# A GNN layer's node stage: next sources issued inside an accumulation, four product buffers, one scalar unit moved to GpSimd and one vector component to TensorE

## The chip, the cores and the metric

The kernel runs on one core of one Trainium2 chip. The metric is the device time of one execution in microseconds (us), the median of the runs. The core's engines are called as in the profile: PE (TensorE, matmuls), PEld (its weight loads), DVE (VectorE), ACT (ScalarE), POOL (GpSimd) and SP (the engine that issues most DMAs).

## The reference

50,000 nodes with 160 features (64 scalars, 32 vectors of 3 components), 50,000 edges. Each row is normalised and clipped at zero; messages along the edges are summed into `agg` per target node; then each node is updated from its own features `h = [xs, xv]` and its sums `agg = [a0, a1]`:

```python
xs, xv = h[:, :64], h[:, 64:].reshape(n, 32, 3)
a0, a1 = agg[:, :64], agg[:, 64:].reshape(n, 32, 3)
u0 = (einsum('nu,nv,uvw->nw', xs, a0, Wu_ss) * INV64
      + einsum('nui,nvi,uvw->nw', xv, a1, Wu_vv) * (INV_SQRT3 * INV32))
u1 = (einsum('nu,nvi,uvw->nwi', xs, a1, Wu_sv) + einsum('nui,nv,uvw->nwi', xv, a0, Wu_vs)) * INV_SQRT2048
u0 = u0 + xs @ Lu_s * INV8
u1 = u1 + einsum('nui,uw->nwi', xv, Lu_v) * INV_SQRT32
out = x + h + concat([u0, u1.reshape(n, 96)])
```

## The kernel before

The program has an edge stage (to about 1,660 us of the span) and a node stage. Only the node stage is touched. It works through 100 tiles of T = 500 nodes, features on the partitions, nodes on the free axis. All three `einsum`s over pairs of features are done as elementwise products of 500 columns a unit, followed by fp32 matmuls of 500 columns that sum over the partitions. PSUM has two accumulators, U0 and U1, and `ring`, six banks used in three pairs that hold one factor of a product.

A tile is four groups. In each, DVE makes in this order, every one a `product`: two `vv` chunks (vector times vector, into `VP[k % 2]`, the first with two of the three components, the second with the third), one `ss` chunk (two scalar units, into a buffer `P`), and two `svs` chunks (scalar times vector, both ways, 3,000 columns, into `P`; three buffers P0 to P2 turn). That is 20 chunks, numbered 0 to 19: group i begins at chunk 5 i.

- ACT fills the ring banks for `vv` and `ss` (`fill`); PE fills them for `svs` with full-width matmuls from `s_a` and `s_b` (`sources(t, u, i, last)`, eight matmul passes pairwise side by side for the two `svs` chunks of group i). `sources(i)` waits until DVE has made the first `vv` chunk of group i, since the bank of the second `svs` is that chunk's.
- POOL makes the scalar units that DVE doesn't (`products`): 12 products G of two units each, g0 to g11, into the buffers `G[g % NB]`, NB = 3. It waits on `taken_g` until PE has taken the last product in that buffer: `last_use`. It also adds the three components of `VP` in place (`add_components`, v0 to v3), in two additions (lines 933, 937) for k = 0 and 1 and in one (line 930) for k = 2 and 3, which stand in `TWO_PARTS`. For those PE takes the third component by itself (w2, w3). Lastly POOL issues the DMA that adds the finished rows to `out`. Its order in a tile is the list `order_g`; x is the DMA.
- PE takes what was made in a written order: chunk by chunk, and after chunk n what `G_AFTER`, `W_AFTER` and `V_AFTER` name. A G, an `ss` chunk, a w or a v is four matmuls of 32 output columns that go side by side through the four 32-column quarters of the array. An `svs` chunk is 2 sides of three such matmuls, in the first three quarters; the fourth quarter has a "rider": one of the four matmuls of v0, v1, v2 or w3 (`RIDERS`) behind each side (`ride`). v0 rides on chunks 3 and 4, v1 on 8 and 9, v2 on 13 and 14. The others (w2, v3) stand alone. Each fp32 matmul is two passes.
- At a tile's end ACT copies U0 and U1 out; PE's next tile begins with `sources(0)`, then turns the old tile's result (`back`), then g0, chunk 2, g1, chunks 3 and 4, `sources(1)`, the linear part (`lin`), and so on. The transposes of the next tile's sums (`turn_sums`) follow chunk 7.

Every engine runs its own list in order, so a wait holds all that stands behind it.

Of the kernel before, what the change touches and what calls it, by code (L numbers as in the profile page):

```python
# [8 lines left out]
ALU = mybir.AluOpType  # L9
# [3 lines left out]
S, V, C3 = 64, 32, 3  # L13
# [3 lines left out]
T = R * SUB  # L17
# [14 lines left out]
KW = V // 4  # L32


SS_SIZES = (2, 2, 2, 2)
SS_DVE = sum(SS_SIZES)
KS_G = SS_DVE // JS
JG = 2
# [626 lines left out]
def nodes(nc, ctx, NT, agg_t, out_t, hs_rows, hv_rows, bs, bv, ident, w_ss, w_vv, w_u, sum_w, lin,  # L665
# [12 lines left out]
    s_b = [sb(f"s_b{u}", [128, T]) for u in range(2)]  # L678
    s_more = sb("s_more", [128, KS - 1, T])
    v_ba = [sb(f"v_ba{u}", [128, 1 + JV, C3, T]) for u in range(2)]  # L680
    v_more = sb("v_more", [128, KV - 1, C3, T])
    NP = 3
    P = [sb(f"P{r}", [128, 2 * C3, T]) for r in range(NP)]
    VP = [sb(f"VP{r}", [128, C3, JV, T]) for r in range(2)]
    NB = 3
    G = [sb(f"G{r}", [128, JG, T]) for r in range(NB)]
    u0 = sb("u0", [128, T])
    u1 = sb("u1", [128, T])
# [20 lines left out]
    made_g = sem("made_g")  # L709
# [67 lines left out]
    NG = len(chunks_g)  # L777


    order_g = ["g", "g", "v", "g", "g", "g", "x", "v", "g", "g", "g", "v", "g", "g", "g", "v", "g"]  # L780

    G_AFTER = [1, 2, 5, 6, 7, 9, 10, 12, 13, 14, 16, 18]
    V_AFTER = [3, 8, 13, 19]
    TWO_PARTS = [2, 3]
    W_AFTER = {2: 11, 3: 18}

# [21 lines left out]
        return max(m for m, (k, j0) in enumerate(chunks_g) if k == n)  # L810

    TURN = 7
    DOUBLE = {13: [0], 14: [1, 2], 18: [3], 19: [4]}
    TAKE_SUMS = 10
    FINISH, LIN = 5, 1

# [92 lines left out]
    @block.gpsimd  # L909
    def _(pool):  # L910
        last_use = [max([m for m in range(g) if m % NB == g % NB], default=None) for g in range(NG)]
        last_use = [max(m for m in range(NG) if m % NB == g % NB) - NG if m is None else m
                    for g, m in enumerate(last_use)]

        def products(t, u, g):
            k, j0 = chunks_g[g]
            pool.wait_ge(s_more_in[k - 1], t * 32 + 32)
            if g == 0:
                pool.wait_ge(h_ready, (t + 1) * COPIES)
            if not (is0(t) and g < NB):  # L920
                pool.wait_ge(taken_g, t * NG + last_use[g] + 1)
            nc.gpsimd.tensor_tensor(  # L922
                G[g % NB][:, :, :], s_a[u][:, j0:j0 + JG, :],
                s_more[:, k - 1, :].unsqueeze(1).broadcast_to((128, JG, T)), ALU.mult).then_inc(made_g, 1)

        def add_components(t, k):
            vp = VP[k % 2]
            pool.wait_ge(made, t * NCH + vv_at[k] + 1)
            if k in TWO_PARTS:
                nc.gpsimd.tensor_tensor(vp[:, 0, :, :], vp[:, 0, :, :], vp[:, 1, :, :], ALU.add)\  # L930
                    .then_inc(added_v, 1)
                return
            nc.gpsimd.tensor_tensor(vp[:, 0, :, :], vp[:, 0, :, :], vp[:, 1, :, :], ALU.add)\  # L933
                .then_inc(half_added, 1)
            whole = [q for q in range(KV) if q not in TWO_PARTS]
            pool.wait_ge(half_added, t * len(whole) + whole.index(k) + 1)
            nc.gpsimd.tensor_tensor(vp[:, 0, :, :], vp[:, 0, :, :], vp[:, 2, :, :], ALU.add)\  # L937
                .then_inc(added_v, 1)

        def add_to_out(t, u):  # L940
            pool.wait_ge(out_made, t + 1)
            pool.sem_inc(passed_pool, 1)
            pool.dma_start(out_t[t], Y[u][:, :, :], accum_op=ALU.add).then_inc(stored[u], 16)

        def body(t, u, last):
            for i, what in enumerate(order_g):
                n = order_g[:i].count(what)
                if what == "g":
                    products(t, u, n)
                elif what == "v":  # L950
                    add_components(t, n)
                elif not is0(t):
                    add_to_out(t - 1, 1 - u)

        tiles(pool, body)
        add_to_out(NT - 1, (NT - 1) % 2)
        for u in range(2):
            pool.wait_ge(stored[u], 8 * NT)
# [127 lines left out]
    def _(pe):  # L1086
# [10 lines left out]
        def sources(t, u, i, last):  # L1097

            pe.wait_ge(made, t * NCH + vv_first[i] + 1)
            if i == 1 and not is0(t):  # L1100
                pe.wait_ge(out_made, t)
            if i == 2 and not last:
                pe.wait_ge(st_ready, t + 2)
            for k, n in ((2 * i, even_at[i]), (2 * i + 1, odd_at[i])):
                first = bank_range[n][0]
                for side, frm in enumerate((s_a[u][0:S, 0, :], s_b[u][S:2 * S, :])):
                    nc.tensor.matmul(ring[:, first + side, 0:T], w_u[S * side:S * side + S, 128 * k:128 * k + 128],  # L1107
                                     frm, start=True, stop=True).then_inc(source_ready, 1)
# [16 lines left out]
        stops = {g: max(n for n, st in enumerate(plan) if g in groups(st[0])) for g in range(2 + C3)}  # L1125
        starts = {g: min(n for n, st in enumerate(plan) if g in groups(st[0])) for g in range(2 + C3)}

        def accumulate(t, at, u, p):
            kind, k, c = plan[at]

            def add(g, w, moving, begin, end):
                to = U1[V * (g - 2):V * (g - 2) + V, 0:T]
                return nc.tensor.matmul(to, w, moving, start=(at == starts[g] and begin),  # L1133
                                        stop=(at == stops[g] and end))

            if kind == "lin":

                for half in range(2):
                    nc.tensor.matmul(U0[V * half:V * half + V, 0:T], lin[0:S, V * half:V * half + V],  # L1139
                                     s_a[u][0:S, 0, :], start=False, stop=False)  # L1140
                for c in range(C3):
                    ins = nc.tensor.matmul(U1[V * c:V * c + V, 0:T], lin[S:128, 0:V], v_ba[u][S:128, 1, c, :],
                                           start=False, stop=False)
            elif kind in ("ss", "ss_g", "vv", "vv2"):
                size = {"ss": ss_size.get(plan[at]), "ss_g": JG, "vv": JV, "vv2": JV}[kind]
                for m in range(size):
                    w = w_vv[:, m * KV + k, :] if kind in ("vv", "vv2") else w_ss[:, (c + m) * KS + k, :]
                    for half in range(2):
                        to = U0[S * (m % 2) + V * half:S * (m % 2) + V * half + V, 0:T]
                        ins = nc.tensor.matmul(to, w[:, V * half:V * half + V], p[:, m, :],  # L1150
                                               start=(at == starts[m % 2] and m < 2),
                                               stop=(at == stops[m % 2] and m >= size - 2))
            else:
                for side in range(2):
                    for c in range(C3):
                        ins = add(2 + c, sum_w[:, k, :], p[:, C3 * side + c, :], side == 0, side == 1)
                    if (at_chunk[at], side) in rides:
                        ride(t, u, (at_chunk[at], side))
            return ins


# [37 lines left out]
        def body(t, u, last):  # L1199
            pe.wait_ge(h_ready, (t + 1) * COPIES)  # L1200
            pe.wait_ge(s_in[u], (t - u) * 16 + 32)
            sources(t, u, 0, last)
            if not is0(t):
                pe.wait_ge(made, t * NCH + filled_last[0] + 1)
                pe.sem_inc(passed_pe, 1)
                back(t - 1)
            at = 0
            for n in range(NCH):
                if n in vv_first[1:]:
                    sources(t, u, vv_first.index(n), last)  # L1210
                if n == vv_first[LIN]:
                    pe.sem_inc(passed_pe, 1)
                    accumulate(t, at, u, None)
                    at += 1
                if chunks[n][0] != "vv":
                    pe.wait_ge(made, t * NCH + n + 1)
                    ins = accumulate(t, at, u, P[p_before[n] % NP])
                    ins.then_inc(taken, 1)
                    at += 1
                for what, m in after.get(n, []):  # L1220
                    if what == "g":
                        pe.wait_ge(made_g, t * NG + m + 1)
                        ins = accumulate(t, at, u, G[m % NB]).then_inc(taken_g, 1)
                    elif what == "w":
                        pe.wait_ge(made, t * NCH + vv_at[m] + 1)
                        accumulate(t, at, u, VP[m % 2][:, 2, :, :])
                    else:
                        pe.wait_ge(added_v, t * KV + m + 1)
                        ins = accumulate(t, at, u, VP[m % 2][:, 0, :, :]).then_inc(taken_v, 1)
                    at += 1  # L1230
                if n == TURN and not last:
                    turn_sums(t + 1)
# [84 lines left out]
```

## Time and profile before

| | us |
|---|---|
| median of 3 runs | 6038.29 (6034.96 to 6038.52) |
| the profiled execution, its own time | 6036.96 |
| its span | 6035.0 |
| busy in the span | PE 5622.8, DVE 5546.0, POOL 5547.1, ACT 2639.6 |

The engines are busy side by side, so their times do not add up. A share near one for three engines at once says that the stage is a chain of hand-overs among them; which of them waits, and for whom, is read tile by tile in the timeline, where one tile takes some 43 us. A matmul's own duration (some 580 ns) contains its way through the array; matmuls in one quarter follow each other every 0.42 us.

### The profile page before, as it was taken

The numbers are of one execution on the slowest core, as the hardware profiler recorded it, in microseconds if no ns is written. First come the engines' busy times: TensorE is split into PE (matmuls) and PEld (weight loads), VectorE is DVE, ScalarE is ACT, GpSimd is POOL, SyncE is SP. The second block draws the span as 40 slices with busy tenths as digits, with TensorE's granted clock in tenths as the row PEclk, the third lists the DMA queues.
The fourth block names the chain that finished last, engine by engine and source line by source line (L and its number), as shares of the span: only waits on it lengthen the run. The fifth ranks groups of instructions, "written<-read, shape, count | busy, mean of one in ns | idle before, by whom it ended". The sixth has DMA issues, their size and how long they took to land.

```text
span 6035.0 us, 125184 instructions
## 1 busy us (share of the span) xinstructions
PE 5622.8 (93%) x41800; PEld 2892.2 (48%) x41800; DVE 5546.0 (92%) x8328; ACT 2639.6 (44%) x4401; POOL 5547.1 (92%) x2729
## 2 busy tenths in 40 slices
PE   4999999999779999999999999999999999999998
PEld 4998898888723333333333333333333333333333
DVE  4877787878679999999999999999999999999998
ACT  3655555555433434343434344444434343434343
POOL 4888888888779999999999999999999999999998
PEclk7999999999989999999999999999999999999999
DMA  8666666666578787878787878787778777777775
GB/s 284 138 122 121 123 125 119 124 124 121 95 165 174 158 173 158 173 158 173 159 172 161 171 161 171 160 171 161 170 161 170 163 170 163 168 165 167 165 166 108
DMA packets 512855, 943.14 MB, mean 156 GB/s; under 512 B 234704, under 2 KB 397888, under 8 KB 494972
## 3 DMA queue, kind: packets, MB, share of 16 engines
q1 hardware_dynamic: 296300, 811.97, 59.5%
q0 software_dynamic: 216400, 129.70, 13.9%
q14 instruction: 131, 1.07, 0.0%
q8 instruction: 24, 0.39, 0.0%
HBM read 745.55 MB, written 226.52 MB: 161 GB/s over the span
## 4 chain that ended last, share of the span: by engine, by line
PE 32%; DVE 26%; issue 12%; ACT 1%; DMA 0%; DVEq 0%; POOL 0%; SPq 0%; ACTq 0%; POOLq 0%
DVE VP L1076 15%; PE U L1150 13%; DVE P L1076 11%; PE ring L1107 6%; PE U L1133 6%; PE U L1182 3%; PE U L1139 2%; ACT ring L998 1%; PE ring L1091 1%; PE ring L1093 1%; DMA v_more<-sum_vectors 0%; DVEq L1054 0%; DVEq L1067 0%; DMA A<-agg 0%; POOL G L922 0%
## 5 line engine op out<-in xcount | busy, mean ns | idle before, releaser
L922 POOL TENSOR_TENSOR G<-s_a,s_more 128x1000 f32<-128x1000 f32 x1200 | 2775.5, 2346 | 31.1 <-DMA s_more<-sum_scalars 31.1
L1076 DVE TENSOR_TENSOR P<-ring,v_ba 128x3000 f32<-128x3000 f32 x800 | 2586.6, 3276 | 18.3 <-PE ring L1107 17.3
L1133 PE MATMUL U<-P,sum_w 128*32 128x500 f32 x9600 | 1454.7, 584 | 122.6 <-DVE P L1076 122.6
L1182 PE MATMUL U<-VP,w_vv 128*32 128x500 f32 x3200 | 1445.9, 584 | 0.3 <-POOL VP L937 0.3
L1076 DVE TENSOR_TENSOR VP<-ring,v_ba 128x2000 f32<-128x2000 f32 (+1 forms) x800 | 1335.8, 1712 | 54.9 <-ACT ring L998 54.9
L1150 PE MATMUL U<-G,w_ss 128*32 128x500 f32 x9600 | 1249.8, 588 | 6.2
L998 ACT ACTIVATE ring<-v_more 128x1000 f32<-128x1000 f32 x600 | 477.8, 796 | 1306.7 <-DVE P L1076 1253.0
L359 POOL DMA_INDIRECT agg<-total,to_i x400 | 812.1, 2030 | 187.8 <-issue 129.3
L1133 PEld LDWEIGHTS U<-P,sum_w 128*32 128x32 f32 x9600 | 364.9, 109 | 927.1 <-issue 489.7
L1107 PE MATMUL ring<-s_a,w_u 64*128 64x500 f32 x1600 | 778.0, 606 | 33.5 <-DVE VP L1076 20.6
L643 PE MATMUL acc<-msg,same 125*125 125x164 f32 x3200 | 782.2, 398 | 1.0 <-ACT total L565 0.9
L1107 PE MATMUL ring<-s_b,w_u 64*128 64x500 f32 x1600 | 778.0, 606 | 0.0
L643 PEld LDWEIGHTS acc<-msg,same 125*125 125x125 f32 x3200 | 749.6, 324 | 1.3 <-issue 1.3
L345 POOL DMA_INDIRECT xg<-x,dst_i x400 | 496.9, 1242 | 148.9 <-issue 116.2
L1150 PEld LDWEIGHTS U<-G,w_ss 128*32 128x32 f32 x9600 | 295.7, 109 | 702.9 <-issue 410.2
L933 POOL TENSOR_TENSOR VP<-VP 128x1000 f32<-128x1000 f32 x200 | 492.0, 2460 | 83.6 <-DVE VP L1076 83.6
L1107 PEld LDWEIGHTS ring<-s_a,w_u 64*128 64x128 f32 x1600 | 267.8, 186 | 548.3 <-issue 282.0
L937 POOL TENSOR_TENSOR VP<-VP 128x1000 f32<-128x1000 f32 x200 | 468.0, 2340 | 15.7
L1076 DVE TENSOR_TENSOR P<-ring,s_a 128x1000 f32<-128x1000 f32 x400 | 476.8, 1192 | 0.0
L930 POOL TENSOR_TENSOR VP<-VP 128x1000 f32<-128x1000 f32 x200 | 469.1, 2345 | 0.7 <-DVE VP L1076 0.7
L998 ACT ACTIVATE ring<-v_ba 128x1000 f32<-128x1000 f32 x200 | 160.0, 800 | 669.9 <-DVE P L1076 648.7
L1150 PE MATMUL U<-P,w_ss 128*32 128x500 f32 x3200 | 408.9, 583 | 0.0
(80 smaller groups left out, 7432.3 us busy)
## 6 DMA issues: line engine op xcount, KB each, us to landing
v_more<-sum_vectors SPq DMA_DIRECT2D x400, 562.5 KB, 11.5
s_a<-h_scalars SPq DMA_DIRECT2D x100, 1000.0 KB, 10.9
v_ba<-h_vectors SPq DMA_DIRECT2D x200, 375.0 KB, 6.1
v_ba<-sum_vectors SPq DMA_DIRECT2D x400, 187.5 KB, 5.3
s_more<-sum_scalars SPq DMA_DIRECT2D x600, 125.0 KB, 6.9
sum_vectors<-st SPq DMA_DIRECT2D x600, 62.5 KB, 1.7
agg<-zeros POOLq DMA_DIRECT2D x25, 1262.5 KB, 36.7
xn<-x SPq DMA_DIRECT2D x100, 312.5 KB
```

Of the source, the lines that this page charges most:

```text
L345: pool.indirect_dma_start(xg[v][:, a, :], None, x, bass.IndirectOffsetOnAxis(ap=dst_i[v][:, a:a + 1], axis=0))\
L359: pool.indirect_dma_start(agg, bass.IndirectOffsetOnAxis(ap=to_i[u][:, a:a + 1], axis=0), total[u][:, a, 0:D], None, compute_op=ALU.add)\
L643: ins = nc.tensor.matmul(acc[0:R, a, 0:D + SUB], same[u][:, b, a:T:SUB], msg[u][:, b, :], start=(b == 0), stop=(b == SUB - 1))
L922: nc.gpsimd.tensor_tensor(G[g % NB][:, :, :], s_a[u][:, j0:j0 + JG, :], s_more[:, k - 1, :].unsqueeze(1).broadcast_to((128, JG, T)), ALU.m ...
L930: nc.gpsimd.tensor_tensor(vp[:, 0, :, :], vp[:, 0, :, :], vp[:, 1, :, :], ALU.add)\
L933: nc.gpsimd.tensor_tensor(vp[:, 0, :, :], vp[:, 0, :, :], vp[:, 1, :, :], ALU.add)\
L998: nc.scalar.activation(banks(n), frm, ACT.Copy).then_inc(copied, 1)
L1076: nc.vector.tensor_tensor(out, banks(n).unsqueeze(2).broadcast_to((128, end - first, repeats, T)), b, ALU.mult).then_inc(made, 1)
L1107: nc.tensor.matmul(ring[:, first + side, 0:T], w_u[S * side:S * side + S, 128 * k:128 * k + 128], frm, start=True, stop=True).then_inc(sou ...
L1133: return nc.tensor.matmul(to, w, moving, start=(at == starts[g] and begin), stop=(at == stops[g] and end))
L1150: ins = nc.tensor.matmul(to, w[:, V * half:V * half + V], p[:, m, :], start=(at == starts[m % 2] and m < 2), stop=(at == stops[m % 2] and ...
L1182: ins = nc.tensor.matmul(to, w[:, V * half:V * half + V], moving, start=(n == first_ride and not half), stop=(n == last_ride))
```

## The change

Six edits, all in `nodes`:

1. `SS_SIZES` (2, 2, 2, 0): group 3 has no `ss` chunk. A tile has 19 chunks and 11 `P` products; the chunks of group 3 are 15 to 18. The two units go to POOL, which makes 13 products, the first of them from `s_b`.
2. `NB = 4`: four buffers G.
3. `TWO_PARTS = [1, 2, 3]`: POOL makes one addition for k = 1; PE takes the third component as w1.
4. `order_g` has one more "g" at its end; G, V and W are taken at other places.
5. `sources(i)` for i = 1 and 2 stands in the accumulation of the second `svs` of the group before (chunks 4 and 9), after its last sum matmul and ahead of its last rider; for i = 3 (`early`) between side 0 and side 1 of chunk 14. `taken` is then counted at the last sum matmul, ahead of the rider.
6. `DOUBLE` follows the new numbers.

```diff
-SS_SIZES = (2, 2, 2, 2)
+SS_SIZES = (2, 2, 2, 0)
-    NB = 3
+    NB = 4
-    order_g = ["g", "g", "v", "g", "g", "g", "x", "v", "g", "g", "g", "v", "g", "g", "g", "v", "g"]
-    G_AFTER = [1, 2, 5, 6, 7, 9, 10, 12, 13, 14, 16, 18]
-    V_AFTER = [3, 8, 13, 19]
-    TWO_PARTS = [2, 3]
-    W_AFTER = {2: 11, 3: 18}
+    order_g = ["g", "g", "v", "g", "g", "g", "x", "v", "g", "g", "g", "v", "g", "g", "g", "v", "g", "g"]
+    G_AFTER = [1, 2, 5, 6, 7, 9, 10, 11, 13, 14, 15, 17, 18]
+    V_AFTER = [3, 8, 13, 18]
+    TWO_PARTS = [1, 2, 3]
+    W_AFTER = {1: 6, 2: 12, 3: 17}
-    DOUBLE = {13: [0], 14: [1, 2], 18: [3], 19: [4]}
+    DOUBLE = {13: [0], 14: [1, 2], 17: [3], 18: [4]}
...
-            pool.wait_ge(s_more_in[k - 1], t * 32 + 32)
+            if k == 0:
+                pool.wait_ge(s_in[u], (t - u) * 16 + 32)
+                by = s_b[u][:, :]
+            else:
+                pool.wait_ge(s_more_in[k - 1], t * 32 + 32)
+                by = s_more[:, k - 1, :]
...
-        def accumulate(t, at, u, p):
+        def accumulate(t, at, u, p, next_sources=None, early=False):
...
                     for c in range(C3):
                         ins = add(2 + c, sum_w[:, k, :], p[:, C3 * side + c, :], side == 0, side == 1)
+                        if next_sources and side == 1 and c == C3 - 1:
+                            ins.then_inc(taken, 1)
+                    if next_sources and side == 1 and not early:
+                        next_sources()
                     if (at_chunk[at], side) in rides:
                         ride(t, u, (at_chunk[at], side))
+                    if next_sources and side == 0 and early:
+                        next_sources()
...
-                if n in vv_first[1:]:
-                    sources(t, u, vv_first.index(n), last)
...
-                    ins = accumulate(t, at, u, P[p_before[n] % NP])
-                    ins.then_inc(taken, 1)
+                    p = P[p_before[n] % NP]
+                    if n in odd_at[:-1]:
+                        i = odd_at.index(n) + 1
+                        accumulate(t, at, u, p, lambda: sources(t, u, i, last), not SS_SIZES[i])
+                    else:
+                        accumulate(t, at, u, p).then_inc(taken, 1)
```

What this does to the lists at three places. First POOL at the turn from one tile to the next, in the loop: v3, the last products and the first two of the next tile (its `s_a1`). Before:

```order
L930 TENSOR_TENSOR VP1<-VP1 128x1000 [waits made]
L921 REGISTER_ALU [waits s_more_in3]
L922 TENSOR_TENSOR G2<-s_a0,s_more 128x1000 [waits taken_g]
L917 ISA
L919 ISA [waits s_more_in1]
L921 ISA [waits h_doubled]
L922 TENSOR_TENSOR G0<-s_a1,s_more 128x1000 [waits taken_g]
L921 REGISTER_ALU [waits s_more_in1]
L922 TENSOR_TENSOR G1<-s_a1,s_more 128x1000 [waits taken_g]
```

Of the change:

```order
L935 TENSOR_TENSOR VP1<-VP1 128x1000 [waits made]
L926 REGISTER_ALU [waits s_more_in3]
L927 TENSOR_TENSOR G3<-s_a0,s_more 128x1000 [waits taken_g]
L926 REGISTER_ALU [waits s_more_in3]
L927 TENSOR_TENSOR G0<-s_a0,s_more 128x1000 [waits taken_g]
L924 ISA [waits s_in1]
L926 REGISTER_ALU [waits h_doubled]
L927 TENSOR_TENSOR G0<-s_a1,s_b1 128x1000 [waits taken_g]
```

The buffer number starts anew with each tile: the last product of a tile (g12) and the first of the next (g0) both go into G0. Before, g11 went into G2 and g0 into G0.

Second, PE at the same turn: the last `svs` chunk with what follows it, up to the next tile's `sources(0)`. Before:

```order
L1133 MATMUL U1<-P2,sum_w 32x500 [waits made]
L1133 MATMUL U1<-P2,sum_w 32x500 x2
L1182 MATMUL U1<-VP1,w_vv 32x500
L1133 MATMUL U1<-P2,sum_w 32x500 x3
L1182 MATMUL U0<-VP1,w_vv 32x500
L1228 REGISTER_ALU
L1150 MATMUL U0<-VP1,w_vv 32x500 [waits added_v]
L1150 MATMUL U0<-VP1,w_vv 32x500 x3
L1200 REGISTER_ALU
L1099 ISA [waits s_in1,h_doubled]
```

Of the change:

```order
L1138 MATMUL U1<-P1,sum_w 32x500 [waits made]
L1138 MATMUL U1<-P1,sum_w 32x500 x2
L1193 MATMUL U1<-VP1,w_vv 32x500
L1138 MATMUL U1<-P1,sum_w 32x500 x3
L1193 MATMUL U0<-VP1,w_vv 32x500
L1235 REGISTER_ALU
L1155 MATMUL U0<-G0,w_ss 32x500 [waits made_g]
L1155 MATMUL U0<-G0,w_ss 32x500 x3
L1241 REGISTER_ALU
L1155 MATMUL U0<-VP1,w_vv 32x500 [waits added_v]
L1155 MATMUL U0<-VP1,w_vv 32x500 x3
```

Between the last `svs` chunk and `sources(0)` stood v3 alone; now g12 and v3 stand there.

Third, PE around `sources(2)`: the end of chunk 9. Before:

```order
L1133 MATMUL U1<-P2,sum_w 32x500 x3
L1182 MATMUL U0<-VP1,w_vv 32x500
L1222 REGISTER_ALU
L1150 MATMUL U0<-G2,w_ss 32x500 [waits made_g]
L1150 MATMUL U0<-G2,w_ss 32x500 x3
L1099 REGISTER_ALU
L1103 REGISTER_ALU [waits made]
L1107 MATMUL ring<-s_a0,w_u 128x500 [waits st_ready]
L1107 MATMUL ring<-s_b0,w_u 128x500
L1107 MATMUL ring<-s_a0,w_u 128x500
```

Of the change:

```order
L1138 MATMUL U1<-P2,sum_w 32x500 x3
L1104 REGISTER_ALU
L1108 REGISTER_ALU [waits made]
L1112 MATMUL ring<-s_a0,w_u 128x500 [waits st_ready]
L1112 MATMUL ring<-s_b0,w_u 128x500
L1112 MATMUL ring<-s_a0,w_u 128x500
L1112 MATMUL ring<-s_b0,w_u 128x500
L1193 MATMUL U0<-VP1,w_vv 32x500
L1235 REGISTER_ALU
L1155 MATMUL U0<-G1,w_ss 32x500 [waits made_g]
```

The product g5 went behind the sources, and so did the last rider of v1, which now has no sum matmuls beside it.

## Rows read from the trace of the kernel before

**Rows 1.** Busy time in one stretch: window, length, engines, PEclk, DMA share, GB/s.
```profile
3000.00:3400.00 400.00, 387.06 (x3135) 139.25 (x3131) 398.37 (x186) 159.75 (x202) 391.04 (x178) 1.00 0.78 164
```

**Rows 2.** Timeline of POOL, one tile: start, us, engine, line, instruction, [idle before].
```profile
3036.66 2.32 POOL L933 TENSOR_TENSOR VP<-VP 128x1000 f32<-128x1000 f32 x1 [0.84 <-DVE VP L1076]
3039.05 2.34 POOL L937 TENSOR_TENSOR VP<-VP 128x1000 f32<-128x1000 f32 x1
3041.36 6.91 POOL L922 TENSOR_TENSOR G<-s_a,s_more 128x1000 f32<-128x1000 f32 x3
3048.21 0.83 POOL L943 DMA_DIRECT2D out<-Y  x1
3048.78 2.63 POOL L933 TENSOR_TENSOR VP<-VP 128x1000 f32<-128x1000 f32 x1
3051.49 2.34 POOL L937 TENSOR_TENSOR VP<-VP 128x1000 f32<-128x1000 f32 x1
3053.78 6.92 POOL L922 TENSOR_TENSOR G<-s_a,s_more 128x1000 f32<-128x1000 f32 x3
3060.67 2.34 POOL L930 TENSOR_TENSOR VP<-VP 128x1000 f32<-128x1000 f32 x1
...
3079.92 2.31 POOL L933 TENSOR_TENSOR VP<-VP 128x1000 f32<-128x1000 f32 x1 [0.79 <-DVE VP L1076]
```

**Rows 3.** Timeline of POOL, the same step 68 tiles later.
```profile
5976.67 2.31 POOL L933 TENSOR_TENSOR VP<-VP 128x1000 f32<-128x1000 f32 x1 [0.85 <-DVE VP L1076]
```

**Rows 4.** Timeline of DVE, groups 2 and 3 and the next tile's start.
```profile
3011.50 3.34 DVE L1076 TENSOR_TENSOR VP<-ring,v_ba 128x2000 f32<-128x2000 f32 x2
3014.75 1.19 DVE L1076 TENSOR_TENSOR P<-ring,s_a 128x1000 f32<-128x1000 f32 x1
3016.11 6.47 DVE L1076 TENSOR_TENSOR P<-ring,v_ba 128x3000 f32<-128x3000 f32 x2 [0.17 <-PE ring L1107]
3022.50 3.34 DVE L1076 TENSOR_TENSOR VP<-ring,v_ba 128x2000 f32<-128x2000 f32 x2
3025.75 1.19 DVE L1076 TENSOR_TENSOR P<-ring,s_a 128x1000 f32<-128x1000 f32 x1
3026.86 6.46 DVE L1076 TENSOR_TENSOR P<-ring,v_ba 128x3000 f32<-128x3000 f32 x2
3033.24 3.34 DVE L1076 TENSOR_TENSOR VP<-ring,v_ba 128x2000 f32<-128x2000 f32 x2
```

**Rows 5.** Groups by shape, 2000 to 6000 us: count | busy, mean ns | idle before.
```profile
L1076 DVE TENSOR_TENSOR VP<-ring,v_ba 128x2000 f32<-128x2000 f32 x370 | 826.1, 2233 | 0.0
```

**Rows 6.** Timeline of PE, places in one tile (sources are line 1107).
```profile
3003.04 0.68 PE L1107 MATMUL ring<-s_a,w_u 64*128 64x500 f32 x1
...
3010.39 0.62 PE L1133 MATMUL U<-P,sum_w 128*32 128x500 f32 x3
3010.62 0.61 PE L1182 MATMUL U<-VP,w_vv 128*32 128x500 f32 x1
...
3014.93 0.68 PE L1107 MATMUL ring<-s_a,w_u 64*128 64x500 f32 x1
...
3020.18 0.59 PE L1133 MATMUL U<-P,sum_w 128*32 128x500 f32 x3
...
3022.10 1.05 PE L1150 MATMUL U<-G,w_ss 128*32 128x500 f32 x8
...
3025.59 0.68 PE L1107 MATMUL ring<-s_a,w_u 64*128 64x500 f32 x1
...
3033.38 0.62 PE L1133 MATMUL U<-P,sum_w 128*32 128x500 f32 x3 [0.39 <-DVE P L1076]
...
3035.08 1.02 PE L1150 MATMUL U<-VP,w_vv 128*32 128x500 f32 x8
3036.03 0.68 PE L1107 MATMUL ring<-s_a,w_u 64*128 64x500 f32 x1
...
3046.26 0.68 PE L1107 MATMUL ring<-s_a,w_u 64*128 64x500 f32 x1
```

More of the change, by code:

```diff
@@ L923, in products @@
                 G[g % NB][:, :, :], s_a[u][:, j0:j0 + JG, :],
-                s_more[:, k - 1, :].unsqueeze(1).broadcast_to((128, JG, T)), ALU.mult).then_inc(made_g, 1)
+                by.unsqueeze(1).broadcast_to((128, JG, T)), ALU.mult).then_inc(made_g, 1)
         def add_components(t, k):
```

## The prediction, made before the changed kernel was run

> **What bounds the kernel now.** I read the busy time of a middle stretch first. In 400 us DVE is busy 398.4, POOL 391.0 and PE 387.1 [rows 1]: a tile has room of 0.2 us on DVE, 1.0 on POOL and 1.4 on PE, so almost nothing can be lengthened unseen. Then one tile in the timelines. The same POOL step comes at 3036.66 and at 5976.67 [rows 2, 3]: 2940.0 us for 68 tiles, **43.235 us a tile**. DVE's list sets that: from 3033.24 back to the same place it runs without a gap but for 0.17 us behind `sources(2)` [rows 4]. POOL waits for DVE once a tile, 0.79 to 0.84 us ahead of v0 [rows 2]; its own work is 43.24 - 0.8 = 42.4 us. PE waits for DVE ahead of the last chunk (0.39 us) and at other places [rows 6]. The order of the three is what the reader is to see: DVE leads, POOL has 0.8 us of slack, and what PE hands back to DVE (the sources) arrives just in time.
>
> **The change part by part, per tile.**
>
> DVE loses one `ss` product: 26.86 - 25.75 = 1.11 us from start to start [rows 4]. Its list would take 43.24 - 1.11 - 0.25 (the late `sources(2)`) = 41.9 us if nothing held it.
>
> POOL loses one addition and gains one product. The addition at line 937 takes 53.78 - 51.49 = 2.29 us from start to start, a product (60.67 - 53.78) / 3 = 2.30 [rows 2]. Net nothing: 42.4 us of work. A product from `s_b` has the shape of one from `s_more`, and I cost it alike; the bounds are the shortest and the longest triple of products, 6.85 and 6.89 us [rows 2], 0.01 us each.
>
> PE loses the `ss` group and gains a G group and w1: one group of four matmuls more, 0.84 us, the two passes of 0.42. Before full-width sources such a group takes 36.03 - 35.08 = 0.95, so the switch costs 0.11 [rows 6].
>
> Now the hand-overs. Four buffers help within a tile, where POOL stays ahead of PE. But the number of the buffer starts anew with the tile: g12 is in G0, and the next instruction of POOL, g0 of the next tile, writes G0. So POOL can't start g0 until PE has taken g12, and PE takes g12 behind chunk 18. Queued behind g0 on POOL are g1 and v0, and v0 is what the first rider of chunk 3 waits for; behind that rider on PE stand `sources(1)` and all the rest. Before, g11 was in G2 and nothing of this existed. I follow this loop once round, from PE's start of g12 to its next start of g12:
>
> a. PE takes g12 in 1.05 us (the group at 3022.10 [rows 6]). POOL starts 0.08 us after a release (DVE's pair ends 3033.24 + 3.34 = 3036.58, v0 starts 3036.66 [rows 2, 4]). Then g0 and g1, 2 x 2.29; v0's two additions, 39.05 - 36.66 = 2.39 and 2.34; PE starts 0.06 after its release (DVE ends 3026.86 + 6.46 = 3033.32, PE starts 3033.38 [rows 4, 6]). Sum 10.5 us. PE's own way to that rider is shorter: g12 0.84, v3 0.95, then from `sources(0)` 3036.03 to `sources(1)` 3046.26 less the two `svs` chunks of 1.70 each and some 0.2 of waiting, 6.6 [rows 6]; together 8.4. PE waits 2.1 us for v0.
>
> b. From the first rider to `sources(1)` the last quarter has three riders of 0.84, and the switch of 0.11: 2.6 us.
>
> c. `sources(1)` to `sources(2)`: 14.93 - 03.04 = 11.89, less the 0.23 by which v1's rider came late (10.39 to 10.62) [rows 6]: 11.66. g5 leaves this stretch and w1 comes in, both 0.84. v1, one addition shorter, comes 2.3 us sooner and its rider should not be late. The rider left behind `sources(1)` stands beside `lin`, which doesn't use its quarter: nothing.
>
> d. `sources(2)` to `sources(3)`: 25.59 - 14.93 = 10.66, less PE's wait for a product, 22.10 - (20.18 + 1.68) = 0.24 [rows 6]: 10.42. Six groups stood here and six stand here now. Side 1 of chunk 14 goes out (0.84), but the last rider of v1 comes in alone, with nothing beside it but the groups that need its quarter too: 0.84 back. I take 10.42.
>
> e. `sources(3)` to the next g12: DVE starts 16.11 - 14.93 = 1.18 us after the sources; its two `svs` take 6.47; 0.06; PE's last chunk takes 35.08 - 33.38 = 1.70 [rows 4, 6]: 9.41. g12 itself is made 42.4 us after g0 was started, so at 1.13 + 42.4 = 43.5, ahead of PE's 44.6.
>
> Sum 10.5 + 2.6 + 11.66 + 10.42 + 9.41 = **44.6 us**, against 43.24. DVE is held at the sources throughout (its `svs` starts 1.18 after each), which swallows the 1.11 us saved. The other waits lie inside: POOL asks for v0, v1, v2, v3 after DVE has made them, and ACT's fills and SP's loads follow at their old distances. `s_more` for k = 2 now waits for g8 instead of g7, one product of 2.3 us later, and its next reader is g5, half a tile on.
>
> The excess is 1.37 us for each of the 99 turns, 135 us. The profiled execution took 6036.96 us (span 6035.0 and 2.0 around it), 1.3 under the median: 6037 + 135 = 6172 in a profile, 6173 as a median.
>
> A rule bears on step b. In the rows the rider at 3010.62 starts 0.23 late, and no later matmul starts ahead of it [rows 6]. The Trainium skill says the same ("TensorE: Matmul & The Clock Gate", The mechanism): matmuls begin and end in the order of the program, without overtaking. By that rule the late rider holds `sources(1)` and the tile takes 44.6 us. If later matmuls could pass it the 2.1 us would be filled with other work and the tile would take 43.3, the third rival below.
>
> **The rivals.**
>
> *The lone rider costs nothing.* If PE makes good the 0.84 of step d, because the other quarters' work moves up, `sources(3)` is bound by DVE instead: from `sources(2)` 1.18 + 6.47, then the first `vv` of group 3, 2.23 [rows 5], some 0.05 to PE and less 0.08 of overlap: 9.85. The loop is then 44.0 us: + 0.8 x 99, 6117. Against it: the groups behind that rider fill all four quarters up to the next sources.
>
> *Only POOL's own loop counts.* If PE and DVE were quick enough, the cycle would be POOL's 42.4 of work, 0.05 from a product's start-to-start to its end, and the hand-over 0.05 + 1.05 + 0.08: 43.6, so + 0.4 x 99, 6075. That is the floor while g12 and g0 share a buffer, whatever PE does.
>
> *POOL doesn't matter, PE and DVE close their own loop.* From the end of DVE's last `svs`: 0.06 + 1.70 + g12 0.84 + v3 0.95 to `sources(0)`; 10.05 to `sources(1)` (46.26 - 36.03 less 0.2 of waiting [rows 6]); 11.66; 10.42; then 1.18 + 6.47 on DVE: 43.3 us, 6045, no change. It asks that POOL's hand-over be hidden, which the order of its list excludes as I read it.
>
> *Faster: the rebalancing works.* POOL's 42.4 is then the bound, with DVE at 41.9 and PE behind it: - 0.84 x 99 = -83, 5955. The mechanism would be that moving the sources forward feeds DVE earlier than I reckon. It decides only if PE takes g12 by the time POOL has ended it and the path from chunk 18 to `sources(0)` costs DVE nothing; that path has grown by g12, 0.84 us, where it had 37.60 - (36.03 + 1.18) = 0.39 of slack (DVE's first `svs` of a tile starts at 3033.24 + 3.25 + 1.11 = 3037.60 [rows 4, 6]).
>
> **How the numbers follow.** Forecast (44.3 to 44.9 a tile) 0.60; the lone rider free 0.15; POOL's own loop 0.10; no change 0.07; faster 0.08. The predicted time is the likeliest one's, 6173. A range from 6065 to 6195 holds about 0.85 of this less what my steps may be off: its lower end is POOL's floor with 10 us of error, its upper end 0.2 us a tile over the forecast. The forecast's own range is 6145 to 6195. A measurement of this kernel tells 0.2%, 12 us, from no change. Faster 0.08, same 0.08, slower 0.84.
>
> **What the changed profile would show.** POOL waits for PE ahead of the first product of each tile, some 2 us, and no longer for DVE ahead of v0. PE's first rider of chunk 3 waits about 2 us for the addition (line 942). DVE waits for the sources in most groups, over 2 us a tile in all, and its busy share falls from over 99% to some 94%. The time from one `sources(2)` to `sources(3)` is 10.4 us, or 9.9 by the first rival. The prediction is wrong if POOL starts g0 right behind g12, or if g12 is taken by PE long before the next chunk 3 has its sources.

## The result and the profile after

| | us |
|---|---|
| before, median of 4 runs | 6037.8 (6034.96 to 6038.52) |
| changed, median of 4 runs | 6268.64 (6267.17 to 6271.95) |
| ratio | 1.0383, 95% interval 1.0370 to 1.0396 |
| changed, span of the profiled execution | 6266.6 |

The change makes the kernel 3.8% slower, 231 us. I had forecast 6173 us with a range from 6065 to 6195: the direction held, the size did not.

The same middle stretch as [rows 1], in the changed kernel:

```profile
3000.00:3400.00 400.00, 386.02 (x3040) 129.01 (x3036) 372.57 (x168) 144.47 (x182) 368.99 (x167) 1.00 0.75 159
```

DVE fell from 398.4 to 372.6 us of 400 and POOL from 391.0 to 369.0; the granted clock of PE is 1.00 in both, its 2.4 GHz level. PE's 386.0 is nearly what it was, but it hides waits: a matmul's own 0.58 us covers a gap up to some 0.16 us, and a lone matmul counts as busy like four side by side. So the tile has to be followed, not the shares.

POOL, the counterpart of [rows 2] (columns as there):

```profile
3009.24 4.64 POOL L927 TENSOR_TENSOR G<-s_a,s_more 128x1000 f32<-128x1000 f32 x2
3016.90 2.33 POOL L927 TENSOR_TENSOR G<-s_a,s_b 128x1000 f32<-128x1000 f32 x1 [3.02 <-PE U L1155]
3019.18 2.31 POOL L927 TENSOR_TENSOR G<-s_a,s_more 128x1000 f32<-128x1000 f32 x1
3021.45 2.34 POOL L938 TENSOR_TENSOR VP<-VP 128x1000 f32<-128x1000 f32 x1
3023.88 2.32 POOL L942 TENSOR_TENSOR VP<-VP 128x1000 f32<-128x1000 f32 x1
...
3052.51 2.33 POOL L935 TENSOR_TENSOR VP<-VP 128x1000 f32<-128x1000 f32 x1 [0.33 <-DVE VP L1081]
...
3062.45 2.33 POOL L927 TENSOR_TENSOR G<-s_a,s_b 128x1000 f32<-128x1000 f32 x1 [3.01 <-PE U L1155]
```

g0 now waits 3.0 us for PE in every tile, and a tile takes 3062.45 - 3016.90 = 45.55 us where it took 43.24. The wait for DVE ahead of v0 is gone; one of 0.3 us ahead of v3 is new.

DVE in group 2 of the changed kernel, the second component of `vv` and the first `svs`:

```profile
3039.78 1.20 DVE L1081 TENSOR_TENSOR VP<-ring,v_ba 128x1000 f32<-128x1000 f32 x1 [1.08 <-ACT ring L1003]
...
3042.71 6.47 DVE L1081 TENSOR_TENSOR P<-ring,v_ba 128x3000 f32<-128x3000 f32 x2 [0.62 <-PE ring L1112]
```

It waits 1.08 us for ACT there and 2.15 us a tile for the sources, at four places; before, it had only the one gap of 0.17 us behind `sources(2)`.

PE at the places of [rows 6], from one g12 to the next:

```profile
3015.76 1.02 PE L1155 MATMUL U<-G,w_ss 128*32 128x500 f32 x8
...
3017.55 0.68 PE L1112 MATMUL ring<-s_a,w_u 64*128 64x500 f32 x1
...
3024.07 1.01 PE L1138 MATMUL U<-P,sum_w 128*32 128x500 f32 x6
3026.25 0.61 PE L1193 MATMUL U<-VP,w_vv 128*32 128x500 f32 x1 [1.16 <-POOL VP L942]
...
3028.90 0.68 PE L1112 MATMUL ring<-s_a,w_u 64*128 64x500 f32 x1
...
3030.78 1.02 PE L1193 MATMUL U<-VP,w_vv 128*32 128x500 f32 x2
3031.73 0.61 PE L1144 MATMUL U<-s_a,lin 64*32 64x500 f32 x2
...
3041.53 0.68 PE L1112 MATMUL ring<-s_a,w_u 64*128 64x500 f32 x1
...
3051.91 0.68 PE L1112 MATMUL ring<-s_a,w_u 64*128 64x500 f32 x1
...
3061.32 1.02 PE L1155 MATMUL U<-G,w_ss 128*32 128x500 f32 x8
```

The lines 1112 from 3028.90 on are `sources(1)`, (2) and (3). Against the five steps of the prediction:

| step | forecast | read off |
|---|---|---|
| a. g12 to the first rider of v0 | 10.5 | 26.25 - 15.76 = 10.49 |
| b. to `sources(1)` | 2.6 | 28.90 - 26.25 = 2.65 |
| c. to `sources(2)` | 11.66 | 41.53 - 28.90 = **12.63** |
| d. to `sources(3)` | 10.42 | 51.91 - 41.53 = 10.38 |
| e. to g12 | 9.41 | 61.32 - 51.91 = 9.41 |
| sum | 44.6 | 45.56 |

One step is off, c, by 0.97 us: 96 us over 99 turns, and 6173 + 96 = 6269. In the rows it lies between 3030.78 and 3031.73: the rider of v0 left behind `sources(1)` runs by itself for 0.95 us, and only then does the linear part (line 1144) begin. In the kernel before, `lin` followed `sources(1)` directly, 1.88 us after their start at 3003.04, where it is now 2.83 us (31.73 - 28.90):

```profile
3004.92 0.61 PE L1139 MATMUL U<-s_a,lin 64*32 64x500 f32 x2
```

### The profile page after: what moved, and what is told of

The parts are those of the page before. It is cut to its first block, busy times and chain, and to the rows that moved or that the text cites. A ratio compares the mean times of both kernels' runs of the same rounds, so it can differ in the third digit from the quotient of the medians.

```text
span 6266.6 us, 126435 instructions
## 1 busy us (share of the span) xinstructions
PE 5843.9 (93%) x42600; PEld 2860.1 (46%) x42600; DVE 5475.1 (87%) x8228; ACT 2576.8 (41%) x4301; POOL 5533.0 (88%) x2729
## 4 chain that ended last, share of the span: by engine, by line
POOL 23%; PE 16%; issue 15%; DMA 11%; SPq 7%; ACT 1%; POOLq 0%; DVE 0%; ACTq 0%; DVEq 0%
POOL G L927 15%; DMA s_b<-sum_scalars 8%; PE U L1155 6%; PE U L1193 5%; POOL VP L938 3%; POOL VP L942 3%; SPq L850 3%; PE ring L1112 3%; DMA sum_vectors<-st 2%; SPq L858 2%; DMA v_more<-sum_vectors 2%; PE U L1144 1%; SPq L848 1%; POOL VP L935 1%; PE ring L1096 1%
## 5 line engine op out<-in xcount | busy, mean ns | idle before, releaser
L927 POOL TENSOR_TENSOR G<-s_a,s_more 128x1000 f32<-128x1000 f32 x1200 | 2818.3, 2460 | 0.7 <-PE U L1155 0.7
L1193 PE MATMUL U<-VP,w_vv 128*32 128x500 f32 x3200 | 1504.4, 587 | 115.4 <-POOL VP L942 115.4
L1138 PE MATMUL U<-P,sum_w 128*32 128x500 f32 x9600 | 1494.5, 586 | 39.2 <-DVE P L1081 39.2
L1155 PE MATMUL U<-G,w_ss 128*32 128x500 f32 x10400 | 1431.5, 585 | 0.0
L935 POOL TENSOR_TENSOR VP<-VP 128x1000 f32<-128x1000 f32 x300 | 753.9, 2513 | 40.4 <-DVE VP L1081 40.4
L1155 PEld LDWEIGHTS U<-G,w_ss 128*32 128x32 f32 x10400 | 363.9, 109 | 711.4 <-issue 675.6
L1193 PEld LDWEIGHTS U<-VP,w_vv 128*32 128x32 f32 x3200 | 294.2, 109 | 642.7 <-issue 438.7
L927 POOL TENSOR_TENSOR G<-s_a,s_b 128x1000 f32<-128x1000 f32 x100 | 232.2, 2322 | 329.9 <-PE U L1155 299.1
L629 PE MATMUL lin<-edge_w,turned 128*125 128x256 f32 x800 | 276.8, 430 | 139.7 <-DVE msg L465 139.7
L984 ACT ACTIVATE s_a<-s_a 64x1000 f32<-64x1000 f32 x400 | 389.3, 1020 | 0.0
```

Source lines behind the costliest of these rows:

```text
L927: nc.gpsimd.tensor_tensor(G[g % NB][:, :, :], s_a[u][:, j0:j0 + JG, :], by.unsqueeze(1).broadcast_to((128, JG, T)), ALU.mult).then_inc(mad ...
L984: nc.scalar.activation(to, frm, ACT.Copy).then_inc(h_ready, 1)
L1193: ins = nc.tensor.matmul(to, w[:, V * half:V * half + V], moving, start=(n == first_ride and not half), stop=(n == last_ride))
```

## The experiments

All of them stand against the kernel before. The tile is the distance of two like sources in the timeline. A ratio whose interval leaves out 1 is taken as a difference, even where it is under 2%.

**Five buffers (e1).**

```diff
-    NB = 4
+    NB = 5
```

> The change with NB = 5, nothing else: the last product of a tile (g12) is then in buffer 2 and the next tile's g0 in buffer 0, last used by g10. Theory (the tile is a loop through the hand-over of buffer 0): POOL no longer waits for PE ahead of g0, v0 is ready before its rider, and the tile falls from 45.56 us to PE's and DVE's own loop, 0.06 + 1.70 + 0.84 + 0.95 + 10.05 + 12.63 + 10.38 + 1.18 + 6.47 = 44.26 us: 6268 - 1.3 x 99 = 6140 us. Rival (the loop runs through the load of s_b, which the chain of the changed profile names with 8% of the span, or through PE alone): no change, 6268 us.

6128.64 us, ratio 1.0151 (1.0134 to 1.0168), tile 44.19 us. POOL at the turn of the tile:

```profile
3013.08 4.64 POOL L927 TENSOR_TENSOR G<-s_a,s_more 128x1000 f32<-128x1000 f32 x2
3017.68 2.35 POOL L927 TENSOR_TENSOR G<-s_a,s_b 128x1000 f32<-128x1000 f32 x1
```

g0 follows g12 without a gap. Without the hand-over of the shared buffer 140 us of the 231 are gone. The rival that the chain of the changed profile suggests (it names the load of `s_b` with 8% of the span, as the releaser of a product) falls: in e1 that load stands at the same place in the list, and POOL doesn't wait for it. The time is 11 us under what I had expected (the tile 44.19 us instead of 44.26); e3 and e7 come out some 9 us under in the same way.

**Rider ahead of the sources (e2), and both edits (e3).**

```diff
-                    if next_sources and side == 1 and not early:
-                        next_sources()
                     if (at_chunk[at], side) in rides:
                         ride(t, u, (at_chunk[at], side))
-                    if next_sources and side == 0 and early:
+                    if next_sources and side == (0 if early else 1):
                         next_sources()
```

> The change with four buffers as it is, but sources(1) and sources(2) issued behind the last rider of v0 and v1, so that each rider goes beside the last three sum matmuls. Theory: lin follows sources(1) at once (0.95 us less in that stretch) but four riders instead of three stand between the late v0 and sources(1) (0.84 more); sources(2) to sources(3) falls from 10.38 to DVE's bound of 9.85. Tile 45.56 - 0.11 - 0.53 = 44.92 us, 6205 us. Rival (the lone riders cost both stretches their full length and nothing else counts): 45.56 - 0.95 - 0.84 = 43.8 us, 6090 us.

6204.5 us, ratio 1.0274 (1.0257 to 1.0292). The sources (1), (2), (3), (0) and (1) of e2:

```profile
3013.33 0.68 PE L1112 MATMUL ring<-s_a,w_u 64*128 64x500 f32 x1
...
3025.01 0.68 PE L1112 MATMUL ring<-s_a,w_u 64*128 64x500 f32 x1
...
3034.87 0.68 PE L1112 MATMUL ring<-s_a,w_u 64*128 64x500 f32 x1 [0.23 <-DVE VP L1081]
...
3046.07 0.68 PE L1112 MATMUL ring<-s_a,w_u 64*128 64x500 f32 x1
...
3058.24 0.68 PE L1112 MATMUL ring<-s_a,w_u 64*128 64x500 f32 x1
```

11.68 for step c and 9.86 for d, as worked out, the latter now held by DVE (0.23 us ahead of `sources(3)`). The tile is 44.91 us: removing both lone riders gains only 0.65 of their 1.8 us, since with the late v0 a fourth rider ahead of `sources(1)` costs what the free `lin` gives.

> Both edits together, five buffers and the rider ahead of the sources. Theory: no hand-over, no lone rider. From the end of DVE's last svs: 0.06 + 1.70 + 0.84 + 0.95 to sources(0), 10.05, 11.68, 9.85, 1.18 + 6.47: 42.8 us a tile, 6268 - 2.78 x 99 = 5993 us, faster than the kernel before. Rival (POOL's own work is the floor and more waits appear on it): 43.2 or more, 6040 us.

5984.43 us, ratio 0.9911 (0.9894 to 0.9927), tile 42.72 us. With both faults out, the change is faster than the kernel before. The two are not additive: 140 us and 64 us alone, 284 us together. `sources(0)` to `sources(1)` shows why: 11.35 us in the change, 12.17 in e2, but 9.98 in e1 and 9.99 in e3. Once v0 is in time, the fourth rider ahead of `sources(1)` runs beside the sum matmuls and costs nothing.

**Without the last rider of v0 (e4).**

```diff
+            if what == "v" and m == 0 and piece == 3:
+                return
...
-            if piece == 3 and what != "w":
+            if piece == (2 if what == "v" and m == 0 else 3) and what != "w":
```

> The change without the last of the four rider matmuls of v0 (the one behind sources(1)); its share of the result is left out, taken_v is counted one rider earlier. Theory (that rider, alone in its quarter, holds lin back by 0.95 us because lin cannot run beside it): sources(1) to sources(2) falls from 12.63 to 11.68 us, the tile to 44.61 us, 6174 us. Rival (the stretch is longer for another reason, w1 or the switch): the rider costs nothing, 6268 us.

This kernel leaves out one matmul's share of the sums, so its output is not the result, and only its time is used. 6173.01 us, ratio 1.0228 (1.0211 to 1.0245). `sources(1)`, the linear part and `sources(2)`:

```profile
3001.31 0.68 PE L1112 MATMUL ring<-s_a,w_u 64*128 64x500 f32 x1
...
3003.18 0.61 PE L1144 MATMUL U<-s_a,lin 64*32 64x500 f32 x2
...
3012.98 0.68 PE L1112 MATMUL ring<-s_a,w_u 64*128 64x500 f32 x1
```

`lin` begins 1.87 us after `sources(1)`, as in the kernel before. Step c is 11.67 us and the kernel takes the time that I had forecast for the change. The 0.97 us are this one matmul.

**The linear part in the rider's shape (e6).** Its matmuls use 128 rows, with weights padded by zeros (`lin_pad`, made once).

```diff
-                    nc.tensor.matmul(U0[V * half:V * half + V, 0:T], lin[0:S, V * half:V * half + V],
-                                     s_a[u][0:S, 0, :], start=False, stop=False)
+                    nc.tensor.matmul(U0[V * half:V * half + V, 0:T], lin_pad[:, V * half:V * half + V],
+                                     s_a[u][:, 0, :], start=False, stop=False)
...
-                    ins = nc.tensor.matmul(U1[V * c:V * c + V, 0:T], lin[S:128, 0:V], v_ba[u][S:128, 1, c, :],
+                    ins = nc.tensor.matmul(U1[V * c:V * c + V, 0:T], lin_pad[:, S:S + V], v_ba[u][:, 1, c, :],
```

> The change as it is, but the linear part's five matmuls have 128 rows like the rider (weights padded with zeros, both halves of the input read), which is the same result. Theory (the rider of 128 rows and the linear matmuls of 64 rows cannot be in the array together, so the lone rider costs its whole length): now they start together, in the trace lin within 0.05 us of the rider, and the pair takes 1.70 us instead of 0.95 + 0.98 = 1.93, though lin's matmuls no longer go two and two by rows: 45.56 - 0.23 = 45.33 us a tile, 6245 us. Rival (a lone rider holds whatever follows, for another reason): lin still starts 0.9 later and then takes 1.7, 6268 + 0.75 x 99 = 6340 us.

6243.26 us, ratio 1.0340 (1.0324 to 1.0356), tile 45.29 us.

```profile
3025.14 0.61 PE L1198 MATMUL U<-VP,w_vv 128*32 128x500 f32 x1
3025.15 0.61 PE L1149 MATMUL U<-s_a,lin_pad 128*32 128x500 f32 x2
```

Rider and linear part start 0.01 us apart. Step c is then 12.36 us, 0.27 less than the 12.63 of the change and not 0.97 less, because the padded linear part is longer itself: with 64 rows its five matmuls start together and take 0.98 us (3031.73 to the next group at 3032.71 in the change), with 128 rows two of them follow two others in the same quarters. Even so, twice the array for the same product is faster here, since it has the neighbour's shape.

**Sources at the old place (e7)**, with five buffers:

```diff
             for n in range(NCH):
+                if n in vv_first[1:]:
+                    sources(t, u, vv_first.index(n), last)
...
-                    if n in odd_at[:-1]:
-                        i = odd_at.index(n) + 1
-                        accumulate(t, at, u, p, lambda: sources(t, u, i, last), not SS_SIZES[i])
-                    else:
-                        accumulate(t, at, u, p).then_inc(taken, 1)
+                    accumulate(t, at, u, p).then_inc(taken, 1)
```

> Five buffers, and edit 5 undone: sources(1) to (3) stand again behind the products that follow the svs chunk. Theory: no lone rider, but g5 is ahead of sources(2) (0.84) and side 1 with g9 ahead of sources(3); loop 0.06 + 1.70 + 0.84 + 0.95 + 10.05 + 12.52 + 10.42 + 1.18 + 6.47 = 44.2 us a tile, 6131 us: the same as five buffers with the sources inside and the rider behind them (6129), so the new place as written brings nothing and with the rider first 1.5 us a tile. Rival (the place of the sources is what costs): 43.2 us or less, 6040 us.

6121.79 us, ratio 1.0142 (1.0127 to 1.0158), tile 44.10 us. Against e1 (6128.64) the new place, with the rider behind, is worth nothing; against e3 (5984.43), with the rider ahead, 137 us.

**The kernel before, with the sources inside (e8)**, rider ahead and no early form:

```diff
                         ins = add(2 + c, sum_w[:, k, :], p[:, C3 * side + c, :], side == 0, side == 1)
+                        if next_sources and side == 1 and c == C3 - 1:
+                            ins.then_inc(taken, 1)
                     if (at_chunk[at], side) in rides:
                         ride(t, u, (at_chunk[at], side))
+                    if next_sources and side == 1:
+                        next_sources()
```

> The kernel before with edit 5 alone, the rider ahead of the sources (no early form, since all groups have their ss chunk). Theory: PE hands DVE the sources in time everywhere, the stall of 0.25 us a tile at sources(2) goes, and DVE's own 42.96 to 43.0 us is the tile: 6037 - 0.25 x 99 = 6012 us. Rival (POOL's late addition v1 still holds the sources): 43.24 us, 6037 us.

6006.93 us, ratio 0.9952 (0.9939 to 0.9966), tile 43.00 us. DVE is then busy throughout:

```profile
3000.00:3400.00 400.00, 389.73 (x3159) 137.79 (x3151) 400.00 (x188) 167.38 (x210) 393.69 (x178) 1.00 0.78 167
```

**Four buffers, another number (e9).**

```diff
+    buf = [g % NB for g in range(NG - 1)] + [2]
...
-                G[g % NB][:, :, :], s_a[u][:, j0:j0 + JG, :],
+                G[buf[g]][:, :, :], s_a[u][:, j0:j0 + JG, :],
```

> The change with its four buffers, but g12 written to buffer 2 instead of buffer 0, so that g0 of the next tile finds buffer 0 last used by g8. Theory (the shared buffer, not the number of buffers, costs the turn): as with five buffers, 44.2 us a tile, 6129 us. Rival (a fifth buffer's depth is what helped): no change, 6268 us, or in between, since g12 must now wait for g10 to be taken.

g12 goes into buffer 2 instead of buffer 0. 6132.82 us, ratio 1.0156 (1.0139 to 1.0173), against 1.0151 for e1. Not the number of buffers but g12 and g0 in the same one cost the turn.

**A version that beats both (e5)**, e3 with two moves:

```diff
-    order_g = ["g", "g", "v", "g", "g", "g", "x", "v", "g", "g", "g", "v", "g", "g", "g", "v", "g", "g"]
+    order_g = ["g", "g", "v", "g", "g", "g", "x", "v", "g", "g", "g", "v", "g", "g", "g", "g", "g", "v"]
-    G_AFTER = [1, 2, 5, 6, 7, 9, 10, 11, 13, 14, 15, 17, 18]
+    G_AFTER = [1, 2, 5, 6, 7, 9, 10, 11, 13, 14, 15, 17, 17]
```

> Five buffers and the rider ahead of the sources, and two moves: POOL makes g11 and g12 ahead of v3, and PE takes g12 behind chunk 17 instead of behind chunk 18. Theory: PE's step from the last svs to sources(0) loses g12 (0.84 us), of which some 0.2 goes into the gap between chunks 17 and 18; the loop is 0.06 + 0.2 + 1.70 + 0.95 + 10.05 + 11.68 + 9.85 + 1.18 + 6.47 = 42.15 us a tile against 42.72, where POOL's own work of 42.2 lies too: 5984 - 0.55 x 99 = 5930 us. Rival (at 42.7 POOL already is the bound): 5984 us, no change against the run with the two edits.

5932.85 us, ratio 0.9828 (0.9815 to 0.9842), tile 42.13 us.

```profile
3000.00:3400.00 400.00, 397.57 (x3284) 144.16 (x3277) 398.44 (x181) 156.45 (x196) 399.04 (x182) 1.00 0.80 170
```

POOL (399.0 of 400) no longer waits for anybody in its timeline, and DVE and PE are within 1.5 us of it: with this much work on POOL, the order of the lists has little left to give.

## Why the prediction was wrong, step by step

- *What bounds the kernel*: held. e8 takes away DVE's one stall and lands on DVE's own 43.00 us.
- *g12 and g0 share a buffer, and v0 makes it PE's wait*: held, by 10.49 us for step a, by e1 and by e9. In the trace the first rider could have started beside the matmuls at 3024.07 and starts at 3026.25, 2.2 us late (forecast 2.1). POOL waits 3.0 us for PE, where I had said some 2: the tile is 1 us longer, and POOL's work is not.
- *Step b*: held. PE starts nothing between side 0 of chunk 3 (two passes from 3024.07) and the late rider at 3026.25, so no later matmul passed it. *Step d*: held, with the rival "the lone rider costs nothing" refuted by 10.38 us; e2, with no lone rider there, has that rival's 9.85 (9.86).
- *Step c*: **this failed.** I wrote that the rider left behind `sources(1)` "stands beside `lin`, which doesn't use its quarter: nothing". It cost 0.97 us a tile, 96 us in all. I had looked at the quarter of the array (columns 96 to 127, which `lin` leaves free) and not at the rows: the rider is a matmul of 128 rows, those of `lin` have 64. e4 takes the rider out and gets 11.67 us; e6 keeps it, gives `lin` 128 rows, and the two run together. The Trainium skill has the rule that I missed ("TensorEngine Tiling (Array Packing)", Key Properties): a change of tiling mode drains the engine, while tiles of one mode run side by side. The trace agrees as far as it goes: the two start 0.95 us apart in two modes and 0.01 us apart in one. That the engine is empty in between is not shown, since the ends of matmuls in the profile are modelled.
- *Step e, and that the sources hold DVE*: held, 9.41 us; DVE waits 2.15 us a tile for them, and its share is 93% (forecast some 94).
- *ACT's fills follow at their old distances*: not so in group 2, where DVE waits 1.08 us for one. It costs nothing, since DVE then still waits 0.62 us for `sources(2)`.
- *POOL waits for v1, v2, v3 lie inside*: nearly; v3 waits 0.3 us for DVE, which costs nothing since g0 waits 3.0 behind it.
- *The other slower or equal rivals*: POOL's own loop (43.6 us a tile) asked that PE be quick enough, but from g12 to g12 the way through PE and DVE takes 45.56. The loop of PE and DVE alone (43.3) is what e1 leaves: 44.19 us, within 0.1 us of the rival's 43.3 and the 0.97 us of step c.
- *The faster rival*: wrong for this kernel, right for the idea. With both faults out and two moves more, e5 comes to POOL's work as the bound, at 42.13 us a tile where the rival had 42.4.
- *The range*: its upper end took 0.2 us a tile for the sum of my steps. No term that I had set at nothing had a bound of its own; the lone rider at its full 0.95 us gives 6267 as the forecast, and the measured 6268.64 would have been inside.

## What to carry to other kernels

A buffer number that starts anew with each iteration hides a depth of one at the turn, whenever the count of uses is one more than a multiple of the number of buffers; a count of buffers is read together with the count of uses. Work moved out from among its companions into a place of its own can cost its whole length, for two reasons that both occurred here: what follows has another tile shape, in rows or in columns (the rider of v0, 0.95 us), or what follows has the same shape but needs the same quarter (the rider of v1, 0.84 us as forecast). In e6 it ran beside the work that follows, which has its shape and leaves its quarter alone. And where three engines are within 3% of each other, follow one closed loop of hand-overs through the trace and add it up: its steps were good to 0.05 us here, except the one with a term that I had set to zero by argument.

## What the runs showed of the hardware

Two matmuls in different quarters of the columns start 0.01 us apart where both have 128 rows (e6), and 0.95 us apart where the first has 128 and the second 64 (the changed kernel): 0.84 us for the two passes of the first, and the 0.11 us that a group also loses ahead of full-width sources. Padding the 64-row matmuls to 128 rows made five of them and the rider 0.27 us shorter a tile (45.56 to 45.29).
